# A decoder block on eight cores: one load moved to another queue, one memset moved to VectorE, two small operations dropped, TensorE's fillers laid out anew

## Chip, cores and metric

One Trainium2 chip, 8 cores. Each core computes 4 of the 32 sequences, and the cores exchange nothing. The metric is the device time of one execution, which is that of the slowest of the eight cores, in microseconds (us).

## What is computed

x and ctx are 32 x 128 x 128 in float32. Three sub-layers follow each other, each ended by a layer norm:

```
x = LN(x + mixer(x))            # rmsnorm, causal conv of 4 taps, silu, in_proj -> dt, v, gate
                                # L = clip(cumsum of -dt in chunks of 32, -20, 0); chunk scan; carry between the
                                # 4 chunks of a sequence: cum = clip(cumsum(L at the chunk ends), -80, 0)
                                # ncd = clip(cum - max(cum), -20, 0); seeds * exp(-ncd), carries * exp(ncd)
x = LN(x + attention(x, ctx))   # 16 heads of 8; of each row's 128 scores only the 32 largest are kept
x = LN(x + ffn(x))              # weights and activations quantised to 8 bits, 128 -> 512 -> 128
```

## The kernel before

Nothing is tiled over sizes: a tile is one sequence of 128 tokens by 128 channels. The mixer runs in three groups (`MIXER_GROUPS`: sequence 0, sequence 1, sequences 2 and 3), the output part in three other groups. Between them lies the attention in 32 units (`UNITS`), each of one sequence and two heads. For each unit VectorE finds the 32 largest scores of each row in four rounds of eight (`top_round`: a MAX8 for each head, line 842, and a MATCH_REPLACE8 that takes the found ones out, line 862). TensorE, ScalarE and GpSimd do the rest of a unit: scores, score minus the 32nd largest (`gap`), score minus the largest (`fall`), a rank product that bars what lies below, the exponential, and the product with the values. Scores of up to 8 units may lie ready.

All five engines walk through one hand-written list, `ORDER`, of entries such as `top.12` or `rank.3`; each engine carries out, in this order, those entries that it has a function for. So an entry that waits holds up all later entries of its engine. A number behind the point is the group, the unit, or for `top` the round (four to a unit).

Names that matter here:

- `vec` is the table `early` (norm scales, conv weights, biases; 71 KB). SyncE's queue issues it second, behind `x` of sequence 0. `xs_first` (VectorE, line 873) needs it and the factor `rms`; `rms_factor` (ScalarE) needs `masks_set`, which GpSimd raises after its memsets in `masks`.
- `setup_mix` (GpSimd) zeroes `qT` (128 x 2048 float32, line 643) and then builds `mixkron`. `q_copy` later writes the four quadrants of `qT` on the diagonal.
- `dt_cap.0` (VectorE, tile `dtm`, line 492) stands between ScalarE's `dt_exp.0` (tile `dte`) and `softplus.0` (tile `dt_`), on the way of sequence 0 through the mixer. `k_copy_low.0` (tile `kmaskT`) is ScalarE's work between these two.
- `chunk_decay` works out the decay between chunks in four small operations, on VectorE for group 0 and on GpSimd for groups 1 and 2: `cd` (cap at 80), `cm` (minus the first chunk's), `cn` (cap at 20), `hop` (difference of neighbours). `chunk_exps` and `seed` follow.
- Fillers are matmuls whose result nobody reads. `warm.n` (`keep_busy`) issues `WARM[n]` of them into a free bank. `pad.n` (`add_zeros`) issues `PAD[n]` products with zeros into the bank `ps_probsT` between the products of a unit. All have the shape 128 x 256 in bf16. There are 56 in `warm` (32 up to the first `top`, 24 after the last one) and 43 in `pad`.

The rest of the list of loads, in SyncE's order: x of sequence 0, early, ctx of sequence 0, three quarters of `weights`... each waited for by its own semaphore.

Of the kernel before, what the change touches and what calls it, by code (L numbers as in the profile page):

```python
# [93 lines left out]
def head_masks():  # L94
# [33 lines left out]
    weigh.3 mixer_sum.1 mixer_mean.1 rank.3 dt_cap.2 mixer_spread.1 times_v.1 top.23 barred.3 top.24 mixer_rstd.1
    gaps.5 pad.3 turn_gaps.4 softplus.2 bar_rest.3 top.25 mixer_offset.1 exps.3 falls.5 x1.1 weigh.4 signs.4 top.26
    quantise_w1.0 x1_turn.1 rank.4 x1T_copy.1 barred.4 top.27 project_q.1 top.28 q_copy.1 pad.4 turn_gaps.5  # L130
# [6 lines left out]
    turn_gaps.8 exps.7 times_v.5 top.44 signs.8 falls.9 weigh.8 barred.8 chunk_cum.2 top.45 vin.2 rank.8 times_v.6
    chunk_decay.2 times_v.7 state.2 turn_gaps.9 bar_rest.8 top.46 scores.13 chunk_exps.2 exps.8 seed.2
    scores_copy.13 gate_cap.2 top.47 signs.9 weigh.9 carry_cum.2 top.48 mixer_residual.2 carry.2 gate_sigmoid.2
    rank.9 scores.14 top.49 barred.9 fold_copy.2 gaps.10 pad.5 bar_rest.9 top.50 mix.2 exps.9 falls.10 turn_gaps.10  # L140
    ctx_copy.0 mx_copy.2 weigh.10 top.51 signs.10 gated.2 top.52 scores_copy.14 gaps.11 rank.10 barred.10
    project_out.2 top.53 gaps.12 mixer_sum.2 pad.6 bar_rest.10 scores.15 top.54 exps.10 mixer_mean.2 times_v.8
    falls.11 mixer_spread.2 times_v.9 top.55 falls.12 turn_gaps.11 top.56 mixer_rstd.2 weigh.11 signs.11
    mixer_offset.2 gaps.13 top.57 pad.7 rank.11 x1.2 quantise_w2.0 top.58 barred.11 pad.8 x1_turn.2 scores_copy.15
    x1T_copy.2 turn_gaps.12 times_v.10 top.59 signs.12 top.60 bar_rest.11 project_q.2 exps.11 fold.3 q_copy.2 top.61
    scores.16 top.62 weigh.12 scores_copy.16 rank.12 inverse.0 times_v.11 top.63 barred.12 scores.17 top.64
    fold_copy.3 turn_gaps.13 scores_copy.17 bar_rest.12 signs.13 top.65 falls.13 rank.13 exps.12 top.66 barred.13
    gaps.14 weigh.13 exps.13 top.67 falls.14 bar_rest.13 turn_gaps.14 top.68 scores.18 signs.14 gaps.15 weigh.14
    top.69 scores_copy.18 residual.0 rank.14 barred.14 falls.15 scores.19 top.70 scores_copy.19 gaps.16 pad.9
    bar_rest.14 turn_gaps.15 exps.14 scores.20 top.71 signs.15 gaps.17 top.72 weigh.15 scores_copy.20 rank.15  # L150
    barred.15 falls.16 top.73 scores.21 scores_copy.21 residual.1 pad.10 bar_rest.15 turn_gaps.16 top.74 exps.15
    quantise_bias.0 scores.22 signs.16 weigh.16 top.75 scores_copy.22 rank.16 top.76 barred.16 times_v.12 times_v.13
    falls.17 exps.16 top.77 bar_rest.16 turn_gaps.17 turn_weights.0 gaps.18 signs.17 top.78 weigh.17 falls.18
    copy_weights.0 rank.17 top.79 times_v.14 normalise.0 top.80 times_v.15 barred.17 scores.23 ctx_copy.1 top.81
    bar_rest.17 inverse.1 turn_gaps.18 hidden_bias.0 exps.17 normalise.1 signs.18 attn_residual.0 top.82 gaps.19
    on_turn.0 scores_copy.23 weigh.18 oT_copy.0 gaps.20 top.83 rank.18 barred.18 top.84 scores.24 attn_out.0
    scores_copy.24 turn_gaps.19 falls.19 top.85 attn_sum.0 bar_rest.18 times_v.16 falls.20 exps.18 times_v.17 top.86
    signs.19 weigh.19 attn_mean.0 attn_spread.0 rank.19 top.87 scores.25 top.88 barred.19 scores_copy.25 attn_rstd.0
    pad.11 bar_rest.19 turn_gaps.20 top.89 scores.26 exps.19 attn_offset.0 signs.20 gaps.21 weigh.20 top.90
    barred.20 falls.21 rank.20 times_v.18 top.91 times_v.19 top.92 x2.0 bar_rest.20 turn_gaps.21 exps.20 clip_x2.0  # L160
    top.93 signs.21 weigh.21 scores_copy.26 gaps.22 rank.21 top.94 barred.21 scores.27 falls.22 scores_copy.27
    top.95 pad.12 bar_rest.21 turn_gaps.22 gaps.23 top.96 exps.21 scores.28 signs.22 weigh.22 falls.23 top.97
    x2_round.0 rank.22 scores_copy.28 gaps.24 xq_turn.0 barred.22 top.98 xqT_copy.0 pad.13 bar_rest.22 exps.22
    turn_gaps.23 scores.29 top.99 signs.23 top.100 weigh.23 scores_copy.29 rank.23 barred.23 neg_max.24 top.101
    ffn_residual.0 falls.24 sum_of_top.24 pad.14 bar_rest.23 top.102 turn_gaps.24 times_v.20 falls.25 exps.23
    times_v.21 signs.24 top.103 gaps.25 hidden.0 top.104 h_round.0 weigh.24 hidden_bias.1 neg_max.25 top.105 rank.24
    clip_hidden.0 times_v.22 barred.24 times_v.23 top.106 sum_of_top.25 turn_gaps.25 scores.30 signs.25 top.107
    bar_rest.24 top.108 rank.25 scores_copy.30 ctx_copy.2 exps.24 scores.31 top.109 barred.25 weigh.25 inverse.2
    relu.0 bar_rest.25 top.110 gaps.26 turn_gaps.26 residual.2 top.111 scores_copy.31 top.112 signs.26 normalise.2
    attn_residual.2 falls.26 attn_residual.1 exps.25 on_turn.1 rank.26 top.113 oT_copy.1 times_v.24 neg_max.26  # L170
# [66 lines left out]
def decoder_kernel(nc, x, ctx, early, late, in_proj_w, weights, w1, w2, ffn_bias, out):  # L237
    with ExitStack() as es:
# [582 lines left out]
        def _(v):  # L821
# [209 lines left out]
            for step, n in ORDER:  # L1031
                run(step, n)
# [872 lines left out]
```

## Time and profile before

| | |
|---|---|
| median of 3 runs | 140.86 us (140.56 to 142.45) |
| profiled execution, its own time | 141.53 us |
| span of its slowest core (core 2) | 139.7 us |
| spans of the eight cores | 136.9, 138.5, 139.7, 136.9, 136.8, 137.0, 137.8, 138.4 us |
| their mean granted TensorE clock | 0.997, 0.983, 0.971, 1.000, 0.997, 0.997, 0.988, 0.986 |
| busy on core 2: TensorE, VectorE, ScalarE, GpSimd | 87%, 84%, 83%, 67% |

The span is from the first to the last instruction of a core; what lies around it is 141.53 - 139.7 = 1.83 us. The profile's granted clock is 1.00 for TensorE's upper level (2.4 GHz) and 0.50 for its lower one (1.2 GHz). Core 2 is the page's core; other cores of the same execution are asked for by number.

### The profile page before, as it was taken

The numbers are of one execution on the slowest core, as the hardware profiler recorded it, in microseconds if no ns is written. First come the engines' busy times: TensorE is split into PE (matmuls) and PEld (weight loads), VectorE is DVE, ScalarE is ACT, GpSimd is POOL, SyncE is SP. The second block draws the span as 40 slices with busy tenths as digits, with TensorE's granted clock in tenths as the row PEclk, the third lists the DMA queues.
The fourth block names the chain that finished last, engine by engine and source line by source line (L and its number), as shares of the span: only waits on it lengthen the run. The fifth ranks groups of instructions, "written<-read, shape, count | busy, mean of one in ns | idle before, by whom it ended". The sixth has DMA issues, their size and how long they took to land.

```text
span 139.7 us, 3358 instructions; the slowest of 8 cores (136.8 to 139.7 us)
## 1 busy us (share of the span) xinstructions
PE 121.2 (87%) x836; PEld 94.8 (68%) x836; DVE 117.3 (84%) x697; ACT 115.3 (83%) x390; POOL 93.0 (67%) x192
## 2 busy tenths in 40 slices
PE   6597777999987989979897999999899989889990
PEld 3574565867764889846684868796677779767750
DVE  0548588999999999899998999999999999962342
ACT  5066887899889998669999577988999999999872
POOL 7989558679969849979798448363653975450410
PEclk9999997799999999999999599999999999999998
DMA  2981000000000000000000000000000000000011
GB/s 53 213 240 63 2 5 0 5 0 0 0 2 0 5 0 2 0 0 7 0 0 0 0 5 5 2 0 0 5 2 0 0 0 7 0 0 2 5 38 38
DMA packets 3069, 2.46 MB, mean 18 GB/s; under 512 B 229, under 2 KB 2794, under 8 KB 3050
## 3 DMA queue, kind: packets, MB, share of 16 engines
q1 hardware_dynamic: 3050, 2.25, 6.2%
q8 instruction: 7, 0.11, 0.3%
q14 instruction: 12, 0.10, 0.2%
HBM read 1.99 MB, written 0.26 MB: 16 GB/s over the span
## 4 chain that ended last, share of the span: by engine, by line
PE 31%; DVE 26%; ACT 24%; issue 8%; POOL 5%; DMA 2%; SPq 0%; ACTq 0%; POOLq 0%; DVEq 0%
DVE top L842 10%; DVE rest L862 10%; PE ps_probsT L1449 9%; PE ps_scores L1449 6%; PE ps_d L1449 4%; PE ps_rank L1449 3%; PE ps_ctx L1449 3%; ACT top_exps L1281 3%; DMA vec<-in_early 2%; ACT signT L1294 2%; ACT qT L1040 2%; PE ps_rank L1680 2%; ACT barredT L1303 2%; DVE cum L929 1%; ACT prT L1320 1%
## 5 line engine op out<-in xcount | busy, mean ns | idle before, releaser
L842 DVE MAX8 top<-rest 128x8 f32<-128x128 f32 x192 | 45.7, 280 | 0.0
L862 DVE MATCH_REPLACE8 rest<-top,rest 128x128 f32<-128x128 f32 x130 | 34.8, 276 | 0.0
L784 POOL TENSOR_TENSOR fall<-sc_sb,top 128x256 f32<-128x256 f32 x31 | 19.0, 617 | 5.9 <-PE ps_probsT L1449 4.1
L1449 PE MATMUL ps_scores<-kmaskT,qT 128*128 128x256 f32 x62 | 20.7, 416 | 2.6 <-ACT sc_sb L1040 2.0
L774 POOL TENSOR_TENSOR gap<-sc_sb,top 128x256 f32<-128x256 f32 x31 | 19.0, 617 | 4.7 <-PE ps_rank L1680 3.9
L1449 PE MATMUL ps_probsT<-ident_sb,fall 128*128 128x128 f32 x124 | 19.7, 283 | 0.0
L1449 PE MATMUL ps_probsT<-half,zeros 128*128 128x256 bf16 x74 | 15.9, 274 | 4.1 <-ACT prT L1320 3.5
L1449 PEld LDWEIGHTS ps_probsT<-ident_sb,fall 128*128 128x128 f32 x124 | 17.0, 198 | 1.0 <-issue 0.3
L1303 ACT ACTIVATE barredT<-ps_rank,cst 128x256 bf16<-128x256 f32 x31 | 14.6, 471 | 3.5 <-PE ps_rank L1449 2.8
L862 DVE MATCH_REPLACE8 rest<-top,sc_sb 128x128 f32<-128x128 f32 x64 | 17.1, 275 | 0.0
L842 DVE MAX8 top<-sc_sb 128x8 f32<-128x128 f32 x64 | 15.1, 277 | 1.1 <-ACT sc_sb L1040 1.1
L1296 ACT ACTIVATE nonzeroT<-signT 128x256 bf16<-128x256 bf16 x31 | 12.9, 417 | 1.0
L1449 PEld LDWEIGHTS ps_scores<-kmaskT,qT 128*128 128x128 f32 x62 | 9.8, 198 | 5.2 <-ACT sc_sb L1040 2.2
L1449 PEld LDWEIGHTS ps_probsT<-half,zeros 128*128 128x128 bf16 x74 | 7.3, 99 | 8.9 <-issue 6.2
L1320 ACT ACTIVATE prT<-ps_probsT 128x256 f32<-128x256 f32 x31 | 11.7, 376 | 1.9 <-PE ps_probsT L1449 1.7
L1680 PE MATMUL ps_rank<-ident_sb,gap 128*128 128x128 f32 x62 | 12.7, 288 | 0.6 <-ACT barredT L1303 0.5
L1294 ACT ACTIVATE signT<-ps_rank 128x256 bf16<-128x256 f32 x31 | 11.8, 381 | 0.7 <-PE ps_rank L1680 0.6
L1449 PEld LDWEIGHTS ps_ctx<-vaug,prT 128*128 128x128 f32 x96 | 12.1, 192 | 0.3
L1040 ACT ACTIVATE sc_sb<-ps_scores 128x256 f32<-128x256 f32 x31 | 11.7, 378 | 0.5 <-PE ps_scores L1449 0.2
L1449 PE MATMUL ps_ctx<-vaug,prT 128*128 128x9 f32 x96 | 11.7, 244 | 0.0
L862 DVE MATCH_VALUE_LOAD rest<-top,rest 128x8 f32 x130 | 10.0, 77 | 0.0
L1449 PE MATMUL ps_rank<-signT,by_sign 128*128 128x256 bf16 x31 | 8.6, 277 | 1.0 <-ACT signT L1294 1.0
(342 smaller groups left out, 299.4 us busy)
## 6 DMA issues: line engine op xcount, KB each, us to landing
w_sb<-in_w SPq DMA_DIRECT2D x2, 256.0 KB
wts<-in_weights SPq DMA_DIRECT2D x2, 192.0 KB, 4.3
win_sb<-in_in_proj_w SPq DMA_DIRECT2D x1, 256.0 KB, 4.2
cst<-in_late SPq DMA_DIRECT2D x1, 204.5 KB, 4.2
x_sb<-in_x SPq DMA_DIRECT2D x1, 192.0 KB, 6.7
ctx_sb<-in_ctx SPq DMA_DIRECT2D x1, 192.0 KB, 6.8
out<-out_sb SPq DMA_DIRECT2D x1, 128.0 KB, 1.8
out<-out_sb SPq DMA_DIRECT2D x2, 64.0 KB, 1.5
```

The costliest lines, as they stand in the source:

```text
L774: g_.tensor_tensor(gap[:, u % MARKS, :, :], sc_sb[:, s, :, :], top[:, s, :, TOPK - 1:TOPK].broadcast_to([P, HG, S]), ALU.subtract)\
L784: g_.tensor_tensor(fall[:, u % MARKS, :, :], sc_sb[:, s, :, :], top[:, s, :, 0:1].broadcast_to([P, HG, S]), ALU.subtract)\
L842: ins = v.max(top[:, s, j, 8 * r:8 * r + 8], left(j))
L862: ins = v.match_replace(rest[:, u % RESTS, j, :], top[:, s, j, 8 * r:8 * r + 8], left(j), TAKEN)
L1040: return a.activation(out_, in_, ACT.Identity, bias=bias, scale=scale)
L1281: ins = a.activation(top_exps[:, j, :], top[:, u % SLOTS, j, :], ACT.Exp, bias=negmax[:, u % SLOTS, j:j + 1], scale=SCALE, accum_out=sums[ ...
L1294: a.activation(signT[:, n, :], ps_rank[:, GAP_AT], ACT.Sign).then_inc(q["signs_made"], 1)
L1296: a.activation(nonzeroT[:, n, :], signT[:, n, :], ACT.Square).then_inc(q["nonzero_made"], 1)
L1303: a.activation(barredT[:, u % MARKS, :], ps_rank[:, RANK_AT], ACT.Relu, bias=rank_from)\
L1320: ins = a.activation(out_, in_, ACT.Exp, scale=SCALE)
L1449: return t.matmul(out_, lhsT, rhs, start=start, stop=stop)
L1680: ins = t.transpose(ps_rank[:, token(j)], gap[:, u % MARKS, j, :], ident)
```

## The change

1. The load of `early` is issued by ScalarE's queue, ahead of its table load, and no longer by SyncE's.
2. `qT` is zeroed by VectorE as its first instruction. `setup_mix` waits for this instead of zeroing it.
3. `chunk_decay` has two operations in place of four: the cap at 80 and the subtraction of the first chunk's sum go. `chunk_cum` starts its sums at the second chunk (the mask `keepc` is set there), and the first element of `cn` is set to zero once in `masks`. (The cap at 80 doesn't bind: three chunks of at most 20 each sum to 60 at most, and what matters is capped at 20 after it.)
4. The fillers: `WARM` has 66 in 13 entries (35 up to the first `top`, 31 in the tail), `PAD` has 23 in 4, and a new kind, `idle`, has 24 in 9; it writes to the upper half of the bank `ps_ctx`, and may stand anywhere. Of the old pads 0, 2, and 9 to 14 go, and 3, 4, 7 and 8 become `idle`. New places are `idle.1` (5, after `x1.1`), `idle.3` (1), `idle.6` (4, between `falls.13` and `rank.13`), `idle.7` (3, after `signs.21`) and `idle.8` (1).

```diff
-WARM = (9, 3, 1, 9, 2, 2, 3, 3, 2, 13, 2, 7,)
-TAIL_FROM = 8
-PAD = (1, 8, 2, 3, 3, 2, 2, 1, 3, 1, 1, 3, 1, 3, 1, 8,)
+WARM = (11, 2, 2, 6, 3, 2, 4, 1, 4, 3, 18, 1, 9,)
+TAIL_FROM = 9
+IDLE = (3, 5, 3, 1, 1, 3, 4, 3, 1,)
+PAD = (10, 3, 2, 8,)
...
-            sp.dma_start(vec[:, :], early[:, :]).then_inc(q["early_loaded"], 16)
...
                 which = MIXER_GROUPS[g]
-                r, cdv = crows(which), by_seq(cd, which)
                 self.e.wait_ge(*m[g].at("cdr_ready"))
-                self.st.done(self.e.tensor_scalar(cd[:, r], cdr[:, r], 80.0, None, ALU.min))
-                self.st.wait()
-                self.st.done(self.e.tensor_tensor(by_seq(cm, which), cdv,
-                                                  cdv[:, :, 0:1].broadcast_to([P, len(which), NCH]), ALU.subtract))
-                self.st.wait()
-                self.st.done(self.e.tensor_scalar(cn[:, r], cm[:, r], 20.0, None, ALU.min))
+                self.e.wait_ge(q["masks_set"], 1)
+                self.st.done(self.e.tensor_scalar(by_seq(cn, which)[:, :, 1:], by_seq(cdr, which)[:, :, 1:], 20.0, None,
+                                                  ALU.min))
...
-                for t in (fade, seeds):
+                for t in (fade, seeds, cn):
                     st.done(g_.memset(t.rearrange("p (b c) -> p b c", b=SB)[:, :, 0:1], 0.0))
...
-                st.done(g_.memset(keepc.rearrange("p (b c) -> p b c", b=SB)[:, :, 0:1], 0.0))
+                st.done(g_.memset(keepc.rearrange("p (b c) -> p b c", b=SB)[:, :, 1:2], 0.0))
...
             def setup_mix(_):
 
-                st.done(g_.memset(qT[:, :, :, :], 0.0))
-                st.wait()
+                g_.wait_ge(q["dve_steps"], 1)
                 g_.wait_ge(q["late_loaded"], 16)
...
             def chunk_cum(g):
-                r = crows(MIXER_GROUPS[g])
-                scan(g, "cc_ready", cdr[:, r], keepc[:, r], chunks(cc, MIXER_GROUPS[g])[:, :, CHUNK - 1], "cdr_ready")
+                which = MIXER_GROUPS[g]
+                r = slice(NCH * which[0] + 1, NCH * (which[-1] + 1))
+                scan(g, "cc_ready", cdr[:, r], keepc[:, r], chunks(cc, which)[:, 1:, CHUNK - 1], "cdr_ready")
...
+            def padding():
+
+                st.done(v.memset(qT[:, :, :, :], 0.0))
...
+            padding()
             for step, n in ORDER:
                 run(step, n)
...
+            a.dma_start(vec[:, :], early[:, :]).then_inc(q["early_loaded"], 16)
             a.preload_act_table_set("natural_log_exp_and_others")
...
+            def keep_going(n):
+
+                for _ in range(IDLE[n]):
+                    mm(ps_ctx[:, HG * S:].rearrange("p (j s) -> p j s", j=HG), half[:, :],
+                       half[:, :].unsqueeze(1).broadcast_to([P, HG, S]))
```

## Rows read from the trace of the kernel before

**Rows 1.** Cores: span of each, mean granted TensorE clock.

```profile
core 1: 138.5 us, clock 0.983
core 2: 139.7 us, clock 0.971
core 3: 136.9 us, clock 1.000
...
core 6: 137.8 us, clock 0.988
```

**Rows 2.** Timeline, core 2, 0 to 5 us: start, duration, engine, instruction, idle before.

```profile
0.79 1.28 ACT L1441 ACT_TABLE_LOAD   x1 [0.79 <-PEq L1894]
...
1.24 0.42 SPq L442 DMA_DIRECT2D vec<-in_early  x1
...
2.55 0.31 ACT L1085 ACTIVATE junk<-x_sb 128x128 f32<-128x128 f32 x1 [0.48 <-DMA x_sb<-in_x]
...
2.79 0.11 POOL L623 MEMSET keepc<- 128x4 f32 x1
...
3.38 0.20 ACT L1073 ACTIVATE rms<-lnv 128x1 f32<-128x1 f32 x1
...
4.51 0.38 DVE L873 SCALAR_TENSOR_TENSOR xs<-x_sb,rms,vec 128x128 f32<-128x128 f32 x1 [4.51 <-DMA vec<-in_early]
```

**Rows 3.** DMA issues, core 2: queue, size, us from issue to landing.

```profile
vec<-in_early SPq DMA_DIRECT2D x1, 71.0 KB, 3.2
x_sb<-in_x SPq DMA_DIRECT2D x1, 64.0 KB, 1.7
```

**Rows 4.** Timeline, core 2, 7 to 12 us.

```profile
7.13 1.97 PE L1449 MATMUL ps_d<-half 128*128 128x256 bf16 x9
...
7.67 0.25 DVE L483 TENSOR_SCALAR zm<-ze 128x128 f32<-128x128 f32 x1 [0.38 <-ACT ze L1106]
...
9.52 1.80 POOL L643 MEMSET qT<- 128x2048 f32 x1 [0.15 <-POOL pick L659]
...
9.77 0.80 ACT L1040 ACTIVATE kmaskT<-ps_ctx,bkmask,vec 128x128 f32<-128x128 f32 x2
...
9.90 1.50 DVE L492 TENSOR_SCALAR dtm<-dte 128x128 f32<-128x128 f32 x1 [0.98 <-ACT dte L1128]
...
11.44 0.31 ACT L1134 ACTIVATE dt_<-dtm 128x128 f32<-128x128 f32 x1 [0.87 <-DVE dtm L492]
```

**Rows 5.** Timeline, core 3, 9 to 12 us.

```profile
10.52 0.81 ACT L1040 ACTIVATE kmaskT<-ps_ctx,bkmask,vec 128x128 f32<-128x128 f32 x2
...
11.54 0.31 ACT L1134 ACTIVATE dt_<-dtm 128x128 f32<-128x128 f32 x1 [0.20 <-DVE dtm L492]
```

**Rows 6.** Timeline, core 2, group 0's first chunk decay operation.

```profile
13.28 0.16 DVE L548 TENSOR_SCALAR cd<-cdr 128x4 f32<-128x4 f32 x1
```

**Rows 7.** Chain of work that ended last, core 3, group 2's chunk decay: start, us.

```profile
57.62 0.24 POOL cd L548
```

**Rows 8.** TensorE by stretch, core 3: length, busy (count), granted clock, DMA.

```profile
22.00:24.00 2.00, 1.30 (x10) 1.00 0.00 0
72.00:75.00 3.00, 2.27 (x15) 1.00 0.00 0
```

**Rows 9.** The same, core 6, then core 1.

```profile
22.00:24.00 2.00, 1.22 (x4) 0.60 0.00 0
75.00:78.00 3.00, 2.76 (x12) 0.62 0.00 0
```

**Rows 10.** Timeline, core 3, TensorE at rank.13.

```profile
74.74 0.28 PE L1449 MATMUL ps_rank<-signT,by_sign 128*128 128x256 bf16 x1 [0.43 <-ACT signT L1294]
```

**Rows 11.** Waits, VectorE, core 3, after 18 us: awaited; total us, times, longest.

```profile
DVE last_rden L999 <- ACT top_exps L1281: 1.5, 1, 1.5
```

**Rows 12.** Timeline, core 3, the tail.

```profile
128.67 1.59 PE L1449 MATMUL ps_rank<-half 128*128 128x256 bf16 x13
...
130.56 0.33 PE L1794 MATMUL ps_d<-ident_sb,q 128*128 128x128 f32 x1 [0.30 <-DVE q L974]
```

More of the change, by code:

```diff
@@ L128 @@
[L128 to L130 removed]
+    weigh.2 scores_copy.6 seed.1 silu.2 k_copy_low.2 rank.2 carry_cum.1 top.17 mixer_residual.1 pad.0 mix.1 carry.1
+    gate_sigmoid.1 top.18 gaps.3 barred.2 top.19 mx_copy.1 turn_gaps.3 falls.3 signs.3 top.20 project_dt.2 gated.1
@@ L131 @@
+    bar_rest.2 scores.7 gaps.4 top.21 dt_exp.2 times_v.0 exps.2 project_out.1 falls.4 scores_copy.7 top.22 weigh.3
+    mixer_sum.1 mixer_mean.1 rank.3 dt_cap.2 mixer_spread.1 times_v.1 top.23 barred.3 top.24 mixer_rstd.1 gaps.5
+    idle.0 turn_gaps.4 softplus.2 bar_rest.3 top.25 mixer_offset.1 exps.3 falls.5 x1.1 idle.1 weigh.4 signs.4 top.26
+    quantise_w1.0 x1_turn.1 rank.4 x1T_copy.1 barred.4 top.27 project_q.1 top.28 q_copy.1 idle.2 turn_gaps.5
     bar_rest.4 scores.8 top.29 exps.4 scores_copy.8 signs.5 top.30 scores.9 weigh.5 k_copy_high.2 top.31 rank.5
@@ L137 @@
[L137 to L170, printed above, removed]
-    barred.26 gaps.27 attn_out.1 sum_of_top.26 top.114 times_v.25 neg_max.27 turn_gaps.27 weigh.26 attn_sum.1
@@ L182 @@
-    clip_hidden.2 out_mean.1 out_spread.1 out_rstd.1 warm.11 ffn_out.2 out_offset.1 out.1 out_sum.2 out_rstd.2 out.2
+    scores_copy.9 idle.3 turn_gaps.6 gaps.7 signs.6 top.35 fold.0 falls.6 top.36 exps.5 gaps.8 fold_copy.0 top.37
+    weigh.6 v_copy.2 falls.7 rank.6 top.38 barred.6 scores.10 rope.2 project_gate.2 scores_copy.10 top.39
+    turn_gaps.7 exps.6 bar_rest.6 scores.11 cum.2 fold.1 gate_exp.2 top.40 signs.7 cap_cum.2 weigh.7 scores_copy.11
+    top.41 fold_copy.1 rank.7 scores.12 decay.2 barred.7 top.42 fold.2 scores_copy.12 gaps.9 decays.2 bar_rest.7
@@ new lines @@
+    top.43 falls.8 turn_gaps.8 exps.7 times_v.5 top.44 signs.8 falls.9 weigh.8 barred.8 chunk_cum.2 top.45 vin.2
+    rank.8 times_v.6 chunk_decay.2 times_v.7 state.2 turn_gaps.9 bar_rest.8 top.46 scores.13 chunk_exps.2 exps.8
+    seed.2 scores_copy.13 gate_cap.2 top.47 signs.9 weigh.9 carry_cum.2 top.48 mixer_residual.2 carry.2
+    gate_sigmoid.2 rank.9 scores.14 top.49 barred.9 fold_copy.2 gaps.10 pad.1 bar_rest.9 top.50 mix.2 exps.9
+    falls.10 turn_gaps.10 ctx_copy.0 mx_copy.2 weigh.10 top.51 signs.10 gated.2 top.52 scores_copy.14 gaps.11
@@ new lines @@
+    rank.10 barred.10 project_out.2 top.53 gaps.12 mixer_sum.2 pad.2 bar_rest.10 scores.15 top.54 exps.10
+    mixer_mean.2 times_v.8 falls.11 mixer_spread.2 times_v.9 top.55 falls.12 turn_gaps.11 top.56 mixer_rstd.2
+    weigh.11 signs.11 mixer_offset.2 gaps.13 top.57 idle.4 rank.11 x1.2 quantise_w2.0 top.58 barred.11 idle.5
+    x1_turn.2 scores_copy.15 x1T_copy.2 turn_gaps.12 times_v.10 top.59 signs.12 top.60 bar_rest.11 project_q.2
+    exps.11 fold.3 q_copy.2 top.61 scores.16 top.62 weigh.12 scores_copy.16 rank.12 inverse.0 times_v.11 top.63
@@ new lines @@
+    falls.22 scores_copy.27 top.95 bar_rest.21 turn_gaps.22 gaps.23 top.96 exps.21 scores.28 signs.22 weigh.22
+    falls.23 top.97 x2_round.0 rank.22 scores_copy.28 gaps.24 xq_turn.0 barred.22 top.98 xqT_copy.0 bar_rest.22
+    exps.22 turn_gaps.23 scores.29 top.99 signs.23 top.100 weigh.23 scores_copy.29 rank.23 barred.23 neg_max.24
+    top.101 ffn_residual.0 falls.24 sum_of_top.24 idle.8 bar_rest.23 top.102 turn_gaps.24 times_v.20 falls.25
+    exps.23 times_v.21 signs.24 top.103 gaps.25 hidden.0 top.104 h_round.0 weigh.24 hidden_bias.1 neg_max.25 top.105
```

61 lines of the change are left out of this document (38 added, 23 removed).

## The prediction

> **What bounds the kernel now.** I read the list of cores first, because the time is that of the slowest of eight. Core 3 holds the full clock throughout and ends at 136.9 us; cores 6, 1 and 2 have a lower mean clock and end at 137.8, 138.5 and 139.7 [rows 1]. All do the same work, so there are two things to predict: the span of an undisturbed core, and what the slowest core loses to TensorE's lower clock.
>
> TensorE by stretches shows where it is lost. Core 6 is at the upper level (2.4 GHz) everywhere but around 22 to 26 us, where the row shows 0.60, a mixture with the lower one (1.2 GHz); core 1 everywhere but around 75 to 80 us, 0.62 [rows 9]. On undisturbed core 3 the stretches at or just ahead of these places have TensorE busy 1.30 of 2.00 and 2.27 of 3.00 us [rows 8]. A drop at 22 costs 137.8 - 136.9 = 0.9 us, one at 75 costs 138.5 - 136.9 = 1.6; core 2 has both and loses 139.7 - 136.9 = 2.8 [rows 1]. The median of the runs stands below the profiled execution: 140.86 - 1.83 = 139.0 of span, 2.1 above an undisturbed core, so some of its runs have fewer drops. I start from 136.9 + 2.1.
>
> Up to the first `top` the undisturbed core is one chain through sequence 0's mixer, shared by all engines. The timeline of that stretch is read for each instruction that waits for something off this chain. There are two. VectorE's first instruction waits 4.51 us for the early table, although `rms` is done at 3.38 + 0.20 = 3.58 [rows 2]. And `dtm`, a capped copy that costs 0.25 us elsewhere (the same kind and shape, `zm`), takes 1.50 and ends at 11.40, just behind GpSimd's memset of `qT`, which ends at 9.52 + 1.80 = 11.32 [rows 4]. After the first `top`, VectorE runs without a gap to the last one on core 3, but at the end it waits 1.5 us for ScalarE's sums [rows 11]: from about 57 us the chain of waits goes over GpSimd, ScalarE and TensorE, not over VectorE. So a gain in front moves both, and a gain on these other engines still counts after it.
>
> **The early table.** Issued at 1.24, it lets `xs` start at 4.51 [rows 2]. ScalarE's queue can issue it where its table load now starts, at 0.79. If it lands as long after its issue as now, 3.2 us [rows 3], it gains 1.24 - 0.79 = 0.45, and `xs` starts at about 4.06. The other bound is the 1.7 us of x, of nearly the same size [rows 3]: then `rms` at 3.58 decides and the gain is 0.93. Below: nothing, if both loads get in each other's way. I take 0.45, from the row of the same table. The table load then starts after the issue, at about 1.21 (an issue takes 0.42) and ends 1.28 later at 2.5, where x lands (ScalarE takes it up at 2.55) [rows 2]; this costs 0 to 0.1, hidden as long as early is later than `rms`, and 0.1 if not. All later loads of SyncE's queue move up one place, by up to 0.46; I count nothing for it.
>
> The Trainium skill, "DMA: Bandwidth & Descriptors", section "Issuing engines are not separate DMA queues", says that loads from different engines share the same 16 DMA engines and that a second issuer saves only issue time. By this rule the saving is the 0.45 above, and the hope of 1.7 us is idle; no run here shows it yet.
>
> **The memset.** Off GpSimd, the stall of `dtm` goes: 1.50 - 0.25 = 1.25 us. But what is late next is ScalarE: it copies `kmaskT` until 9.77 + 0.80 = 10.57 and only then takes `dt_`, which now starts at 11.44. So core 2 gains 11.44 - 10.57 = 0.87 at `dt_` [rows 4]. Core 3 reached this place later: its `kmaskT` starts at 10.52 against 9.77 and ends at 11.33, with `dt_` at 11.54, so only 0.21 would be gained [rows 5]; the memset hid this lateness. What can make it late are the nine fillers of `warm.3`, queued on TensorE behind a product that waits for a load. They are six in the changed kernel; nine take 1.97 us [rows 4], 0.21 each, so three are 0.6 less. So core 3 gains 0.2 + 0.6 = 0.8, core 2 0.87, and I take 0.7, as `kmaskT` and the loads may each be a little late; bounds 0.2 and 0.9. On VectorE the memset begins at about 0.8, with nothing to do until 4.06: 3.3 us of cover against 1.80, its price on GpSimd [rows 4]. Its price on VectorE is not in the trace; up to 3.3 it costs nothing. What waits for it is only `mixkron`, at 9.5.
>
> The Trainium skill's "VectorE: DVE Perf Modes", section "Zero memsets can be issued as uint32 (trn2)", has a memset at one cycle per element; at the 0.96 GHz that the page gives for the engine an estimate from it is 2048 / 0.96 = 2.13 us, which also fits.
>
> **The chunk decays.** On VectorE two operations go from the chain of group 0. Each is 0.16 us long and the next one starts 0.20 after it [rows 6], so 0.4. `fin` behind them can't start before `shrink` of ScalarE is there, some 0.3 earlier than now, and ScalarE's `fade` moves with `hop`. I take 0.3, bounds 0.2 and 0.4. In groups 1 and 2 they go from GpSimd. For group 2 they stand on the chain of waits at 0.24 each [rows 7], 0.5. Between this and the end the chain passes GpSimd's own backlog and TensorE; I take 0.3, bounds 0 and 0.5. The extra memset of `cn` on GpSimd is one of its short ones, before `masks_set`; that ends at 2.90 now [rows 2], far ahead of 4.06. The new wait on `masks_set` in `chunk_decay` is for something 10 us past.
>
> **The fillers on an undisturbed core.** Thirteen take 1.59 us [rows 12], 12 starts and one full length of 0.28 [rows 10], so 0.11 each. In front, `warm.7` and `warm.8` have five where three were, around `mix` and `project_out`; three fill the time in which VectorE forms `y`, the rest costs up to 0.2; I take 0.1. In the middle, ten pads go from units 14 to 23 and eight of `idle` come; most stood or will stand in waits, as the four of `idle.6` (0.44 us) in the 0.43 us that TensorE waits for signs at rank.13 [rows 10]. The net two and the places: gain 0.2, bounds -0.3 and 0.6. In the tail, 18 where 13 stood end at 128.67 + 18 x 0.11 = 130.65, past the 130.56 at which the transpose of `q` could start [rows 12]: cost 0.1, and the last group, nine for seven, another 0.1.
>
> **Sum, undisturbed core:** 0.45 + 0.7 + 0.3 - 0.1 in front, 0.3 + 0.2 in the middle, -0.2 in the tail: 1.65. With all bounds at the bad end it is 0 + 0.2 + 0.2 - 0.2 + 0 - 0.3 - 0.3, about -0.4; at the good end 0.93 + 0.9 + 0.4 + 0.5 + 0.6 = 3.3. Both ends at once are unlikely; I use 0.9 to 2.6. So 136.9 - 1.65 = 135.25.
>
> **The drops.** What TensorE did ahead of the drop at 75 has a gap: 2.27 busy of 3.00 [rows 8]; `idle.6` puts 0.44 us of work there. The place at 22, between `project_q.0` and `scores.2`, gets none: in the profile two of eight cores dropped there, and with eight cores one of them will mostly do so again. So the slowest core loses 0.9 in place of 2.1. That gives 135.25 + 0.9 = 136.15, and with the 1.83 around the span 138.0. Half of the 1.2 regained is a matter of where drops fall, hence the width below.
>
> **Rivals.**
> A (the forecast, 45%): 137.2 to 138.8.
> B, the fillers don't hold the clock, or hold it at 75 and lose it where ten pads were taken out (units 14 to 23): the slowest core still loses 2.1, so 135.25 + 2.1 + 1.83 = 139.2; 138.8 to 140.0. For it: busy time alone didn't separate core 3 from core 6 at 22 us. Against: where most pads went TensorE is nearly fully busy without them. 20%.
> C, no drop at all: also the place at 22 holds, since all gaps in front are shorter. 135.25 + 1.83 = 137.1, with the front's better bounds 136.0. For it: in the profile half of the cores had no drop that cost them anything. 25%.
> D, the memset merely moves its collision: on VectorE, from 0.8 us, it holds up GpSimd's `masks` as GpSimd's held up `dtm`. `masks_set` would come 1.8 later, at 4.7, `rms` at about 5.3, so `xs` 1.2 later than in A: 139.2. For it: the 1.50 of rows 4, the same two engines. Against: there VectorE read SBUF; here it only writes. 6%.
> The Trainium skill's "SBUF — State Buffer", section "Who interferes with whom", speaks for that: a VectorE instruction with at most one SBUF input outside its two-port modes leaves GpSimd alone, while a capped copy such as `dtm` blocks until the other ends. By this D doesn't happen. Rows 4 agree for `dtm` (1.50 us, ending 0.08 behind the memset).
> E, slower than before: with pads 9 to 14 gone the clock drops in the middle on some core twice more, at 1.6 each (core 1's price): 139.0 - 1.65 + 3.2 + 1.83 = 142.4. It decides from 1.65 / 1.6, a little over one drop more than before. Slower by over 2% would need three. 4%.
> That the change doesn't do what it says is part of D.
>
> **The numbers.** 2% of 140.86 is 2.8 us, about what a measurement of this kernel tells from no change; faster means under 138.04. From A about 55% of its weight lies there (0.25), and all of C: 0.50. Slower by over 2% is a part of E, 0.03. The rest, 0.47, is within 2%. The range leaves out the lowest part of C and most of E: 136.3 to 140.0.
>
> **What would show it.** `xs` at about 4.1, `dtm` at 0.25 to 0.4 us, `dt_` 1.1 to 1.4 us earlier than now, the first `top` 1.3 us earlier; the most disturbed core with one drop, near 20 to 24 us; undisturbed cores at 135.3. It is wrong if early still lands at 4.4, if GpSimd's masks end late, or if the granted clock falls in units 14 to 23.

## The result, and the profile after

The changed kernel takes 139.79 us in the median of 20 runs (139.23 to 141.48); the kernel before, run 20 times beside it, 142.06 (140.34 to 142.45). The first three of those were the 140.86 from which the prediction started; they were among its better ones. The ratio is 0.9876, 95% interval 0.9847 to 0.9904: faster by 1.2%. (This comparison leaves out runs in which a whole die was slowed, so it is not the ratio of the two medians.) The forecast was 138.0, with a range of 136.3 to 140.0: the range held it, the forecast was 1.8 us too low. As a gain, 2.9 us were forecast (from 140.86 to 138.0) and 1.75 measured (1.24% of some 141.5).

The profiled execution took 139.83 us, its slowest core 138.0; around the span lie 1.83, as before. Again the list of cores comes first (span, mean granted clock); it answers to [rows 1].

```profile
core 2: 137.3 us, clock 0.988
core 3: 137.9 us, clock 0.988
core 4: 138.0 us, clock 0.994
...
core 6: 135.2 us, clock 1.000
core 7: 135.3 us, clock 1.000
```

Undisturbed cores are at 135.2 to 135.7, where 135.25 was forecast. Three cores end some 2 us later or more, and one of these, core 4, has no drop ahead of 120 us (its 0.994 comes from the very end of the span). This is the part that the forecast missed.

The undisturbed core first. Timeline of core 6, 0 to 5 us (as [rows 2]: start, duration, engine, instruction, idle before):

```profile
0.79 0.40 ACTq L1443 DMA_DIRECT2D vec<-in_early  x1
...
1.23 1.28 ACT L1444 ACT_TABLE_LOAD   x1 [1.23 <-PEq L1903]
1.29 1.76 DVE L1020 MEMSET qT<- 128x2048 f32 x1 [1.29 <-PEq L1903]
...
2.82 0.11 POOL L620 MEMSET keepc<- 128x4 f32 x1
...
3.00 0.31 ACT L1087 ACTIVATE junk<-x_sb 128x128 f32<-128x128 f32 x1 [0.49 <-DMA x_sb<-in_x]
...
3.83 0.20 ACT L1075 ACTIVATE rms<-lnv 128x1 f32<-128x1 f32 x1
...
4.06 0.35 DVE L869 SCALAR_TENSOR_TENSOR xs<-x_sb,rms,vec 128x128 f32<-128x128 f32 x1 [1.01 <-ACT rms L1075]
```

`xs` starts at 4.06, as forecast, but what it waits for is another thing: `rms`, no longer the table. The loads (size, us from issue to landing) answer to [rows 3]:

```profile
vec<-in_early ACTq DMA_DIRECT2D x1, 71.0 KB, 2.4
x_sb<-in_x SPq DMA_DIRECT2D x1, 64.0 KB, 2.2
```

Issued at the same time, the table lands after 2.4 in place of 3.2 us, and x after 2.2 in place of 1.7. So `rms` is 0.45 later than on core 2 before, and the two effects meet at 4.06. Over all eight cores the table takes 3.1 to 3.6 us before and 2.3 to 2.8 after, x 1.7 to 2.1 before and 2.1 to 2.4 after; so [rows 3] show x at its quickest. GpSimd's short memset beside VectorE's long one takes 0.11 us, as it did before.

Core 6, 7 to 14 us (as [rows 4] and [rows 6]):

```profile
7.12 1.49 PE L1452 MATMUL ps_d<-half 128*128 128x256 bf16 x6
...
9.80 0.23 DVE L493 TENSOR_SCALAR dtm<-dte 128x128 f32<-128x128 f32 x1 [1.29 <-ACT dte L1130]
9.81 0.81 ACT L1042 ACTIVATE kmaskT<-ps_ctx,bkmask,vec 128x128 f32<-128x128 f32 x2
...
10.51 0.30 ACT L1136 ACTIVATE dt_<-dtm 128x128 f32<-128x128 f32 x1
...
12.32 0.15 DVE L549 TENSOR_SCALAR cn<-cdr 128x3 f32<-128x3 f32 x1
...
12.51 0.16 DVE L553 TENSOR_TENSOR hop<-cn 128x3 f32<-128x3 f32 x1
12.90 0.42 DVE L925 TENSOR_TENSOR_SCAN fin<-shrink,vin 128x128 f32<-128x128 f32 x1 [0.23 <-ACT shrink L1151]
...
17.52 0.48 DVE L838 MAX8 top<-sc_sb 128x8 f32<-128x128 f32 x2
```

`dtm` takes 0.23 us in place of 1.50, `dt_` follows `kmaskT` directly, and the first `top` comes at 17.52. Before, it came at 18.82 to 19.01 on seven of the eight cores (core 7, at 20.34, had dropped at 14.5 us). Now the same row differs from core to core: 17.52 to 17.96 on five, 18.44 on core 2, 18.90 on core 3, and 20.35 on core 4. The cores part only behind `dt_`, which starts between 10.51 and 10.96 on all eight. Core 4, with TensorE's rows:

```profile
6.70 1.49 PE L1452 MATMUL ps_d<-half 128*128 128x256 bf16 x6
...
8.90 0.79 PE L1452 MATMUL ps_rank<-xc,win_sb 128*128 128x128 f32 x2 [0.71 <-DVE xc L502]
...
9.91 1.06 PE L1452 MATMUL ps_b<-xc,win_sb 128*128 128x128 f32 x4
...
10.85 0.31 ACT L1136 ACTIVATE dt_<-dtm 128x128 f32<-128x128 f32 x1
11.19 0.85 PE L1452 MATMUL ps_d<-half 128*128 128x256 bf16 x3
...
13.97 0.61 PE L1452 MATMUL ps_d<-half 128*128 128x256 bf16 x2
...
15.44 1.06 PE L1452 MATMUL ps_d<-half 128*128 128x256 bf16 x4
...
20.35 0.47 DVE L838 MAX8 top<-sc_sb 128x8 f32<-128x128 f32 x2
```

The time of like matmuls shows TensorE's level. Four fillers that take 0.60 are 0.11 apart: the upper level (2.4 GHz), as at 12.56 on core 6. Four that take 1.06 are 0.21 apart: the lower one (1.2 GHz). A place where the granted clock itself reads 0.50 bears this out: four products of `xc` and `win_sb` take 1.06 there (core 2, at 23.66, below), as they do on core 4 at 9.91. All cores begin at the lower level; core 6 rises by 10.3 us, core 4 only at about 16. It had stood idle 0.71 us ahead of `project_dt`, but this alone doesn't make a core late (see what stays open). The late rise costs core 4 20.35 - 17.52 = 2.8 us, its whole distance from core 6 (138.0 - 135.2).

Cores 2 and 3 rise at about 11.5 and 12.5 us, have their first `top` 0.9 and 1.4 late, and drop besides. TensorE by stretches, core 2 (length, busy, count, granted clock), and one row from inside:

```profile
20.00:22.00 2.00, 0.99 (x5) 1.00 0.01 4
22.00:24.00 2.00, 1.75 (x6) 0.50 0.00 0
24.00:26.00 2.00, 2.00 (x10) 0.65 0.00 0
...
23.66 1.06 PE L1452 MATMUL ps_d<-xc,win_sb 128*128 128x128 f32 x4
```

Core 3 has 1.38 busy of 2.00 at 20 to 22, and 0.78, 0.50 and 0.86 in the three stretches behind. This is the place of [rows 9]. From the first `top` to the end these two cores take 118.9 and 119.0 us, the six others 117.6 to 117.8: a drop here costs 1.2 to 1.3. The undisturbed cores are as little busy at 20 to 22 us (0.90 to 1.06 of 2.00) and keep their clock, so the busy share doesn't tell which core drops. No core drops at 75 us; core 6 there (compare [rows 8]):

```profile
72.00:75.00 3.00, 2.76 (x19) 1.00 0.00 0
75.00:78.00 3.00, 2.84 (x18) 1.00 0.00 0
```

In the runs of the comparison the cores of full clock (0.995 and more) end at 135.4 (median of 88), those at 0.987 or 0.988 at 137.7 (53), and the slowest of each run at 137.9.

### The profile page after: what moved, and what is told of

The parts are those of the page before. It is cut to its first block, busy times and chain, and to the rows that moved or that the text cites. A ratio compares the mean times of both kernels' runs of the same rounds, so it can differ in the third digit from the quotient of the medians.

```text
span 138.0 us, 3384 instructions; the slowest of 8 cores (135.2 to 138.0 us)
## 1 busy us (share of the span) xinstructions
PE 122.5 (89%) x850; PEld 95.9 (70%) x850; DVE 117.1 (85%) x696; ACT 114.9 (83%) x390; POOL 90.2 (65%) x188
## 4 chain that ended last, share of the span: by engine, by line
PE 31%; DVE 27%; ACT 25%; issue 9%; POOL 5%; DMA 2%; ACTq 0%; POOLq 0%
DVE top L838 11%; DVE rest L858 11%; PE ps_probsT L1452 6%; PE ps_scores L1452 6%; PE ps_rank L1452 5%; PE ps_ctx L1452 3%; PE ps_d L1452 3%; ACT top_exps L1283 3%; ACT barredT L1305 3%; ACT signT L1296 3%; ACT qT L1042 2%; ACT prT L1322 2%; ACT sc_sb L1042 2%; DMA x_sb<-in_x 2%; PE ps_b L1452 2%
## 5 line engine op out<-in xcount | busy, mean ns | idle before, releaser
L1452 PE MATMUL ps_scores<-kmaskT,qT 128*128 128x256 f32 x62 | 19.7, 399 | 2.7 <-ACT sc_sb L1042 2.4
L1452 PE MATMUL ps_probsT<-ident_sb,fall 128*128 128x128 f32 x124 | 18.9, 275 | 0.0
L1452 PEld LDWEIGHTS ps_probsT<-ident_sb,fall 128*128 128x128 f32 x124 | 16.2, 191 | 0.7
L1452 PE MATMUL ps_probsT<-half,zeros 128*128 128x256 bf16 x54 | 11.6, 272 | 2.6 <-ACT prT L1322 2.0
L1689 PE MATMUL ps_rank<-ident_sb,gap 128*128 128x128 f32 x62 | 12.1, 277 | 1.2 <-ACT barredT L1305 1.1
L1452 PEld LDWEIGHTS ps_scores<-kmaskT,qT 128*128 128x128 f32 x62 | 9.3, 190 | 5.3 <-ACT sc_sb L1042 2.2
L1452 PEld LDWEIGHTS ps_probsT<-half,zeros 128*128 128x128 bf16 x54 | 5.2, 97 | 7.3 <-issue 5.1
L858 DVE MATCH_VALUE_LOAD rest<-top,rest 128x8 f32 x130 | 10.3, 79 | 0.0
L1452 PE MATMUL ps_d<-half 128*128 128x256 bf16 x35 | 8.7, 398 | 1.1 <-POOL half L600 1.1
```

Of the source, the lines that this page charges most:

```text
L858: ins = v.match_replace(rest[:, u % RESTS, j, :], top[:, s, j, 8 * r:8 * r + 8], left(j), TAKEN)
L1452: return t.matmul(out_, lhsT, rhs, start=start, stop=stop)
L1689: ins = t.transpose(ps_rank[:, token(j)], gap[:, u % MARKS, j, :], ident)
```

## The experiments

Clocks and spans that are counted below are those of every core in 4 to 10 executions of a kernel. Ratios are to the kernel before, run beside each. The kernels ran on three chips, on which the full-clock cores of the kernel before end at 137.3 (first to eighth experiment), 137.0 (the parts one by one) and 136.9 (the last two); so a difference of 0.3 us between these groups means nothing. "Front" is the stretch up to the first `top`.

**The gaps at 20 us, filled.**

```diff
-IDLE = (3, 5, 3, 1, 1, 3, 4, 3, 1,)
+IDLE = (3, 5, 3, 1, 1, 3, 4, 3, 1, 4, 2, 8,)
... ORDER: idle.9 ahead of project_q.0, idle.10 ahead of scores.1, idle.11 ahead of scores.2
```

> The changed kernel with 14 more fillers (0.11 us each at the upper level) in the three gaps that TensorE has between 18 and 22 us: 4 ahead of project_q.0 (gap 0.49 us), 2 ahead of scores.1 (0.33), 8 ahead of scores.2 (0.94). Theory (what the slowest core loses is one drop of the clock that is due to these gaps, 2.0 to 2.6 us in the changed kernel): no core has a granted clock below 0.995 for the run, undisturbed cores stay at 135.2 to 135.7 or 0.1 later, the slowest one comes to about 136.3 and the time to 138.1 or less, some 1.5 us under the changed kernel. Rival (a drop comes from something else than the work of TensorE in these gaps, or moves on to a later gap): some cores still have a clock of 0.988 and a span of 137 to 138, and the time stays at 139.5 to 140.

The drop is gone: one core in 40 shows 0.987, and that one at 42 to 50 us. The stretches of core 2:

```profile
20.00:22.00 2.00, 1.93 (x13) 1.00 0.00 0
22.00:24.00 2.00, 2.00 (x15) 1.00 0.00 0
```

But the time is 139.98 us (ratio 0.985, 0.9798 to 0.9903). In 4 of 5 executions the slowest core still ends at 137.9 to 138.5, at a clock of 0.994 to 1.000. So the theory was right on the drop and wrong on what the slowest core loses: something without a drop is worth as much. The profiled execution was the one without such a core, so this experiment alone doesn't show what it is.

**The old fillers, the rest as changed.**

```diff
-WARM = (11, 2, 2, 6, 3, 2, 4, 1, 4, 3, 18, 1, 9,)
+WARM = (9, 3, 1, 9, 2, 2, 3, 3, 2, 13, 2, 7,)
... PAD, TAIL_FROM and the places in ORDER as before
```

> The changed kernel with the fillers of the kernel before, in number and place; the other three parts stay. Theory (the new places hold the clock at 75 us, and the place at 22 is not touched by them): undisturbed cores at 135.2 to 135.5, some cores again with two drops (clock 0.97 to 0.98), the slowest at 138.5 to 139.5, the time 140.3 to 141.3. Rival (the new fillers do nothing for the clock): the slowest core at 137.5 to 138, the time at 139.3 to 139.9, as the changed kernel. If warm.3's nine fillers in place of six are what makes a core late in front, the first top comes at 18.5 to 19 us in place of 17.5 to 18.

139.74 us (0.9818, 0.9737 to 0.9898), where 140.3 to 141.3 was expected: no slower than the changed kernel, which is the rival's time. The drop at 75 is back, as the theory had it, on core 6:

```profile
72.00:75.00 3.00, 2.45 (x11) 0.68 0.00 0
75.00:78.00 3.00, 2.98 (x16) 0.76 0.00 0
```

Yet core 6 ends at 135.9, for its first `top` came at 16.99: it had risen within `warm.3`, which took it 1.88 us. The slowest core, 137.7, is one that rose late (`warm.3` 2.13 us, the next two fillers still 0.63, first `top` at 18.79) and dropped near 22. Losses count only where they add up on one core. My guess that nine fillers in `warm.3` make a core late is half right: the three cores that rise within them are the earliest seen so far (16.83 to 17.04), but the other five have their first `top` at 18.22 to 18.79, where 18.5 to 19 was guessed and the changed kernel has 17.5 to 18 on five cores.

**The memset on GpSimd, the rest as changed.**

```diff
-                g_.wait_ge(q["dve_steps"], 1)
+                st.done(g_.memset(qT[:, :, :, :], 0.0))
+                st.wait()
```

> The changed kernel with qT zeroed by GpSimd as before. Theory (the stall of dtm covered both the lateness of ScalarE and the late rise of TensorE's clock, which the change has laid bare on some cores only): dtm takes about 1.5 us again, undisturbed cores end 0.6 to 0.8 later, at 135.9 to 136.3, the first top comes at nearly the same time on all cores (18.3 to 18.8), and the slowest core, which is one with a drop near 22 us, ends 0.4 to 0.9 later: 140.2 to 140.7. Rival (the memset on VectorE is worth the same on every core, the slowest included): all cores 0.7 later, time 140.5. Rival (worth nothing on the slowest core, since that one is late for TensorE's clock anyway): time 139.7 to 139.9.

140.22 us (0.9877, 0.9814 to 0.9939); cores of full clock at 135.8, 0.4 later than with the change, less than expected. Even this isn't sure: the first experiment's, run beside it, end at 135.8 too. Core 3 is the clean case of a late rise. It ends at 137.9:

```profile
core 3: 137.9 us, clock 1.000
```

```profile
11.17 0.85 PE L1452 MATMUL ps_d<-half 128*128 128x256 bf16 x3
...
15.41 1.06 PE L1452 MATMUL ps_d<-half 128*128 128x256 bf16 x4
...
20.13 0.48 DVE L839 MAX8 top<-sc_sb 128x8 f32<-128x128 f32 x2
```

Core 0 of the same execution has its first `top` at 18.02 and ends at 135.7: core 3 is 2.1 later at the `top`, 2.2 at the end. Yet `dt_` starts at 10.97 on core 0 and at 10.96 on core 3: the lateness arises behind the stall. The theory, by which all first tops would come at 18.3 to 18.8, is refuted: they come at 18.02 to 20.13, and the slowest core loses as much as without the stall (138.4 - 135.8 = 2.6).

**The table issued by SyncE, the rest as changed.**

```diff
-            a.dma_start(vec[:, :], early[:, :]).then_inc(q["early_loaded"], 16)
+            sp.dma_start(vec[:, :], early[:, :]).then_inc(q["early_loaded"], 16)
```

> The changed kernel with early issued second on SyncE's queue as before. Theory (x lands 0.45 later when both loads are issued at once, and early comes 0.45 earlier, so that xs starts 0.45 earlier): x lands at 2.5 again, xs starts at 4.5, undisturbed cores end at 135.6 to 136.1, 0.45 later. Rival (the gain in front is taken back by loads that queue behind it, as weights awaited by the first product): undisturbed cores within 0.15 of the changed kernel.

139.42 us (138.38 to 140.23, four runs; ratio 0.9789, 0.9702 to 0.9877; too few to tell). Cores of full clock at 136.0, 0.2 later than in the first experiment. `xs` starts at 3.74 and 3.84 on two cores and at 4.83 to 5.20 on six, as the table lands; with ScalarE's queue it starts at 3.98 to 4.32 in the changed kernel, at 3.80 to 4.82 in the first experiment.

**The new fillers alone, on the kernel before.** Its `WARM`, `PAD`, `IDLE` and `ORDER` are those of the changed kernel.

> The kernel before with the fillers of the changed one, in number and place, and nothing else. Theory (the new places keep the clock at 75 us, and two drops on one core, 3.4 us, are what the slowest core of the kernel before mostly loses; the drop near 22 stays): no core with a clock of 0.971 or 0.983, some with 0.988, the slowest at 137.8 to 138.6, the time 139.7 to 140.4, so the fillers alone give most of what the whole change gives. Rival (the fillers have no part in it, the three parts in front have all of it): clocks of 0.971 again on one or two cores, time 141.8 to 142.3.

140.9 us, ratio 0.9968 (0.9928 to 1.0008). Over 9 executions no core shows a clock under 0.987, where the kernel before beside them had 60 such cores in 21 executions. The place at 22 stays; core 1:

```profile
22.00:24.00 2.00, 1.05 (x4) 0.88 0.00 0
24.00:26.00 2.00, 2.00 (x10) 0.50 0.00 0
```

The clocks are as expected, the time is not: dropped cores end at 138.9, the others at 137.5, and the time gains 0.3% instead of 1%, which may be nothing. The fillers hold the clock at 75. What they are worth in time isn't shown, here or with the rest of the change (second experiment).

**The gaps at 20 us filled, on the kernel before.** The edit of the first experiment, on the other kernel.

> The kernel before with the same 14 fillers between 18 and 22 us as in the first experiment. Theory (the two places lose the clock independently of each other): no clock of 0.988 or 0.971, some cores with 0.983 from the place at 75, the slowest at 138.5 to 139.2, the time 140.4 to 141.0; no core of full clock beyond 137.5, since the stall of dtm covers a late rise in front. Rival (more work at 20 us only moves the drop to another gap): clocks of 0.971 remain and the time stays at 142.1.

140.64 us, 0.9959 (0.9915 to 1.0002). No 0.971 in 80 cores, 16 of 0.982 to 0.986, which end at 138.9. But six have 0.987 or 0.988, where none was expected, and one of these ends at 139.8; where they dropped isn't recorded. Core 3:

```profile
24.00:26.00 2.00, 2.00 (x14) 1.00 0.00 0
...
75.00:78.00 3.00, 2.62 (x11) 0.64 0.00 0
```

In the profiled executions each place is closed without the other reacting.

**Fillers in front and at 20 us.**

```diff
-WARM = (11, 2, 2, 6, 3, 2, 4, 1, 4, 3, 18, 1, 9,)
+WARM = (15, 2, 2, 9, 3, 2, 4, 1, 4, 3, 18, 1, 9,)
... IDLE and ORDER as in the first experiment
```

> The first experiment's kernel with more fillers in front: 15, 2, 2, 9 in warm.0 to warm.3 in place of 11, 2, 2, 6. Theory (with the drop near 22 gone, the slowest core of the first experiment, 138 to 138.5 at a clock of 1.00, is one whose TensorE rose late in front, by gaps around 4 and 8.5 us): every core at 0.11 us a filler by 10.5 us, every first top by 18.5, slowest 136.0 to 136.8, time 137.8 to 138.6. Rival (when TensorE rises is a matter of luck that no filler changes): first tops up to 20 us on single cores, slowest at 138 again, time 139.8 to 140.2. Rival (the fillers hold up project_dt): first tops 0.3 to 0.6 later on all cores and the time 138.5 to 139.2.

137.52 us (136.98 to 138.01), ratio 0.9745 (0.9658 to 0.9831). All cores of the profiled execution end at 135.0 to 135.7; seven have risen by 7.4 us, core 7 only by 10.9, and it has the latest first `top` (18.12). Core 6, risen by 5.3 us:

```profile
5.90 1.15 PE L1452 MATMUL ps_d<-half 128*128 128x256 bf16 x9
...
8.90 0.49 PE L1452 MATMUL ps_rank<-xc,win_sb 128*128 128x128 f32 x2 [1.86 <-DVE xc L502]
...
17.37 0.48 DVE L838 MAX8 top<-sc_sb 128x8 f32<-128x128 f32 x2
```

Nine fillers take 1.15 us here, less than six in the changed kernel (1.49), so they hold up nothing. TensorE then stands idle 1.86 us and keeps its level.

**Fewer fillers in front.** `WARM` begins with 9, 1, 1, 2.

> The changed kernel with fewer fillers in front: 9, 1, 1, 2 in warm.0 to warm.3 in place of 11, 2, 2, 6. Theory (the late rise is made by the gaps of TensorE in front): most cores reach 0.11 us a filler only after 12 us, the first top comes at 19 to 20.5 on most cores, and all cores end 1 to 2.5 later, the time at 140.2 to 142. Rival (TensorE's level in front does not matter, the fillers are only in the way): first tops at 17 to 17.5, some 0.5 earlier, time 139.2 to 139.8.

141.9 us, no faster than the kernel before (1.0033, 0.9991 to 1.0074). Core 4:

```profile
11.18 0.85 PE L1452 MATMUL ps_d<-half 128*128 128x256 bf16 x3
...
15.43 1.06 PE L1452 MATMUL ps_d<-half 128*128 128x256 bf16 x4
...
21.09 0.48 DVE L838 MAX8 top<-sc_sb 128x8 f32<-128x128 f32 x2
```

First tops come at 17.88 to 21.09, and 64 of 80 cores have a clock of 0.988. Eight fillers less, 1.7 us of idle work at 0.21 each, take away all that the change gives. The rival is refuted.

**The parts priced one by one**, on the kernel of the seventh experiment, where neither loss hides them: the memset to GpSimd, the table to SyncE, the decays in four operations (edits as above, or the change's own lines taken back), and the tail with `WARM` 13 and 7 for 18 and 9.

> The kernel of the seventh experiment (15, 2, 2, 9 fillers in front and 14 at 20 us), with qT zeroed by GpSimd. With no drop and no late rise in the way, each part can be priced on all cores. Theory (the stall of dtm is worth what dt_ gains, 0.7 to 1.1 us, since ScalarE's kmaskT is now early on every core): dtm about 1.4 to 1.5 us, the first top 0.7 to 1.1 later than 17.4, cores of full clock at a median of 135.8 to 136.2 in place of 135.1, time 138.2 to 138.8. Rival (the memset is worth as little as in the third experiment, 0.4, as something else is late next): median 135.5, time 137.9.

> The same base with early issued by SyncE, second. Theory (its landing is later by 0.45 and more, and it differs from core to core): xs starts between 3.7 and 5.2 and in the median 0.5 to 0.9 later than the base's 4.1, cores of full clock at a median of 135.6 to 136.0, the slowest some 0.8 later than the base's 135.8, time 138.0 to 138.6. Rival (what xs gains is lost at the next load awaited, so it is worth nothing): median 135.1, time 137.5.

> The same base with the four operations of the chunk decay in all groups. Theory (0.3 in front and 0.3 in the chain of group 2): median of the cores of full clock 135.6 to 135.8, time 138.0 to 138.2. Rival (group 2's are hidden behind GpSimd's backlog, and in front ScalarE's shrink is awaited anyway): 135.1 to 135.4, time 137.5 to 137.8.

> The same base with the tail's fillers of the kernel before: 13 and 7 in place of 18 and 9. Theory (the longer groups stand on the way by 0.1 each): median of the cores of full clock 134.9 to 135.0, time 137.3. Rival (the longer groups keep the clock up in the tail): lower clocks after 125 us, 135.3 to 136, time 137.7 or more.

| | time, us | cores of full clock, median | the part is worth |
|---|---|---|---|
| base | 137.52 | 135.1 | |
| memset back | 138.27 | 135.9 | 0.8 |
| table back | 137.72 | 135.4 | 0.3 |
| decays back | 138.70 | 136.1 | 1.0 |
| shorter tail | 137.51 | 135.0 | -0.1 |

The last column is the difference of the core medians. Base and parts ran on different chips, so each entry is uncertain by some 0.3, and the 0.3 of the table isn't shown by it; the intervals of the ratios, 0.7 to 1.0% to either side, are as wide as the largest entry or wider. Rows of the traces bear out the two large ones. With the memset back, `dtm` takes 1.14 us on core 3 and `dt_` starts at 10.96, in the base at 10.36. The decays are worth more than was thought, some 0.5 in front (on seven cores it is 8.92 to 9.08 us from `project_dt` to the first `top`, on seven cores of the base 8.47 to 8.66) and 0.5 behind: from the first `top` to the end it is 118.1 to 118.3 us, in the base 117.6 to 117.9. With the shorter tail TensorE's clock is 1.00 from 124 to 131 us on all cores, so the longer groups aren't needed there.

**Fillers in front alone.** `WARM` begins with 15, 2, 2, 9; nothing at 20 us.

> The changed kernel with 15, 2, 2, 9 fillers in warm.0 to warm.3 and nothing at 20 us. Theory (the loss of the slowest core is a sum: a drop near 22 costs 1.2, a late rise 0.9 to 2.8, often on the same core): first tops by 18.5 on every core, cores with clock 0.988 at 136.3 to 136.8 in place of 137.7, the slowest at 136.5 to 137.0, time 138.3 to 138.8. Rival (an early rise lengthens the time in which the drop can come, and the drop by itself costs over 2): the slowest at 137.5 to 138, time 139.4 to 139.8, as the changed kernel.

137.92 us (137.62 to 138.08), ratio 0.9771 (0.9715 to 0.9827). Eight of 32 cores drop to 0.987; they end at 135.6 to 136.3, the others at a median of 135.1. The slowest core of the profiled execution had no drop, but the latest first `top` (18.30):

```profile
core 6: 135.9 us, clock 1.000
```

The dropped cores are 0.8 later than the others. Where their drops lay isn't recorded, but cores 4 and 0 of the third experiment give the price of one near 22 directly: first tops at 18.04 and 18.02, ends at 136.9 and 135.7, so 1.2. By the ratios, 0.9876 and 0.9771, the front's fillers give 1.5 us, about what was expected of them. (The medians differ by 1.9, but the kernel before beside them has 142.06 in one case and 140.89 in the other.)

**All gaps.** The seventh experiment's kernel with the shorter tail and nine more fillers ahead of `scores.9`.

> The seventh experiment's kernel with 13 and 7 fillers in the tail and nine more ahead of scores.9, where TensorE waits 1.09 us at about 42 us, and where single cores dropped at 44 to 48 us (mean clock 0.987, 1.2 us later than the others). Theory: no clock of 0.987, median of the cores 135.0, slowest 135.6, time 137.2 to 137.5. Rival (the spread that is left comes from the loads in front alone): the same time as before this edit, 137.5.

137.01 us (136.80 to 137.81, 6 runs), ratio 0.9726 (0.9673 to 0.9778): the best of all, faster than before by 2.2 to 3.3%. No core of 48 is below 0.993. What the last nine fillers and the shorter tail give over the seventh experiment is within the intervals.

## Why the prediction came out as it did

**The undisturbed core: the sum was nearly right.** A gain of 1.65 was forecast, the median of the full-clock cores shows 136.9 - 135.4 = 1.5. From the first `top` to the end: 118.0 on core 3 before, 117.7 on core 6, a gain of 0.3 as forecast. Front: 18.89 - 17.52 = 1.37 on the best core, forecast 1.35, but 0.9 to 1.1 on cores 0, 1 and 5. At `dt_`, table and memset together give 0.5 to 1.3 us, core against core, and 0.8 in the mean, where 0.45 + 0.7 was taken. The single terms, priced on the seventh experiment's kernel, were off: the decays are worth 1.0, not 0.6; the table 0.3 or less, not 0.45; the memset 0.8 (0.7 was taken); the tail's fillers cost nothing that is clear of noise (0.1), not 0.2. They add to more than the 1.5 that the changed kernel's undisturbed cores gained, so that its total came out near the forecast is in part luck.

**The table: the instant was right, the reason was not.** `rms` was counted as done at 3.58. It came at 4.03, as x landed later once both loads were issued together: with the table back on SyncE (fourth experiment) x took 1.8 to 2.1 us again. The Trainium skill's "DMA: Bandwidth & Descriptors", section "Issuing engines are not separate DMA queues", has loads of different issuers run on the same DMA engines and interleave; the 2.4 and 2.2 us above agree, as one lands earlier and the other later. But the table alone gained more than the issue time of 0.45 to which the prediction held it: it landed at 4.44 on core 2 before and at 3.19 on core 6 after, 1.25 earlier, and x 0.5 later.

**Rival D fell.** GpSimd's `keepc` took 0.11 us in the middle of VectorE's memset, and ended at 2.93 where it had ended at 2.90. The Trainium skill's "SBUF — State Buffer", section "Who interferes with whom", said so for an operation of this kind; the trace agrees.

**The place at 75: right.** It was held by the new fillers, lost again with the old ones (second and sixth experiments), and held on the kernel before by the new ones alone (fifth).

**The step that failed** is "so the slowest core loses 0.9 in place of 2.1". The slowest core loses 137.9 - 135.4 = 2.5 us. Of the 0.9, the drop itself was somewhat undersized: 1.2 to 1.3 in the changed kernel. What was missing is a second loss that no term of the sum stands for: TensorE's late rise to the upper level in front, 0.9 to 2.8 us on three of eight cores, which adds to the drop (core 3: 1.4 + 1.3 = 137.9 - 135.2) or stands in its place (core 4: 2.8). More fillers in front take most of it away, with nothing else changed (last experiment but one: first tops by 18.30, the slowest core at 136.2 in the median, time ratio 0.9771 against 0.9876); fewer make it worse (eighth).

The starting point, "2.1", was low as well: it came from three runs with a median of 140.86, where twenty have 142.06. An estimate from the ratio says what was really regained: 1.75 us in all, less the 1.5 of the undisturbed core, leaves some 0.3 for the drops, where 2.1 - 0.9 = 1.2 was forecast.

The prediction's own thought on lateness, "the memset hid this lateness", was about another one: some 0.7 us at `dt_`, and this one was in the sum. The late rise costs its time behind `dt_`, past the place of the stall, and is there with the stall put back (third experiment).

**Of the rivals**, B gives nearly the time measured (139.2), but by a mechanism that didn't occur: nothing was lost at 75, nor in units 14 to 23 (E). A's mechanism, one drop near 22 and none at 75, did occur, without its time. C's condition, no drop, was nearly made in the first experiment and brought no gain.

**What stays open**: why one core rises at 10 us and another at 16 with the same instructions. The number of fillers in front moves it (shown), but the idle time just ahead of `project_dt` doesn't explain it: in the third experiment core 4 is idle there for 0.80 us and has risen by 10.1, core 3 isn't idle at all and rises after 16. Nor is it shown which part of the change brings the late rise. Over 171 full-clock cores in 49 executions of the kernel before none ends over 1 us behind the median, and none of 50 with the new fillers alone (fifth); with the old fillers (second) one of 21 ends 1.1 behind, with the memset put back (third experiment) two of 20 end 2.1 behind, with the table put back (fourth) one of 26 ends 2.4 behind. Also open is what lateness and the drop near 22 have to do with each other. They fall on the same cores: of the 57 cores at 0.987 or 0.988 in the changed kernel's twenty executions 35 end at 137.5 or later, 2 us behind the others and more than a drop alone costs, while of 103 at full clock only two end past 136.5.

## What to carry to other kernels

Where the time is that of the slowest of several cores, forecast the spread as well as the mean: list the same few instructions on every core (here `dt_` and the first `top`), see between which of them the cores part, and take the latest. One profile may hold no late core, and three runs may be lucky ones. A loss on an early core is free, and two losses on one core add up; fixing one of two, as the first experiment did, shows nothing. Give TensorE work from the first microsecond on and in each gap ahead of the main loop: fillers cost 0.11 us each once it has risen, and here seven more of them in front took 1.5 us off, against some 2 for the three edits of the real work together (0.8 + 0.3 + 1.0).

## What the runs showed of the hardware

- The column of the granted clock reads 1.00 in front even while matmuls run at the lower level: on core 4, with fillers 0.21 us apart,

```profile
4.00:8.00 4.00, 3.61 (x16) 1.00 0.81 216
```

  So a core can be 2.1 us late at a mean clock of 1.000 (core 3 of the third experiment); the spacing of like matmuls tells it, the column doesn't.
- Two loads of 64 and 71 KB issued at the same instant by two queues land 2.1 to 2.4 and 2.3 to 2.8 us later, over eight cores; issued 0.45 apart by one queue they took 1.7 to 2.1 and 3.1 to 3.6.
- VectorE zeroes 128 x 2048 float32 in 1.76 us, GpSimd in 1.80. The prediction's estimate for VectorE, 2.13 us, was too high.
- Once risen, TensorE kept its level over 1.86 us idle on core 6 at 7 to 9 us.
